# Raw weights for the first two image tiles with a mean row at eviction, a late gather, a text part padded to 128 rows and a re-ordered closing stage

**Profiler page.** The page is one execution under the profiler, slowest core; times in us unless marked ns, Lnnn a source line. Parts: engine busy times, 40 slices in busy tenths (PEclk is TensorE's granted clock), DMA queues, the critical chain, the costliest instruction groups (busy, mean ns, idle before and its releaser), DMA issues.

```text
span 86.1 us, 1862 instructions; the slowest of 8 cores (83.7 to 86.1 us)
## 1 busy us (share of the span) xinstructions
PE 75.2 (87%) x766; PEld 48.6 (56%) x766; DVE 36.6 (43%) x117; ACT 30.1 (35%) x57; POOL 27.2 (32%) x34
## 2 busy tenths in 40 slices
PE   5999459998999999960899999997968999999970
PEld 5986324454388766530567664775535455987430
DVE  0300359188580789599562031230047906320061
ACT  0600230030544905040504554553443825307600
POOL 2150000300300050599999998400000002760000
PEclk9999985899999999999999999999999999999999
DMA  0689898899970000000000000000000000000003
GB/s 6 169 220 144 75 119 139 257 306 386 315 307 5 4 0 8 0 0 0 0 8 0 0 0 0 8 0 4 8 0 0 0 0 0 8 0 0 0 0 126
DMA packets 2810, 5.64 MB, mean 65 GB/s; under 512 B 457, under 2 KB 1233, under 8 KB 2674
## 3 DMA queue, kind: packets, MB, share of 16 engines
q1 hardware_dynamic: 2464, 5.32, 24.0%
q0 software_dynamic: 48, 0.13, 1.5%
q10 hardware_dynamic: 290, 0.07, 0.5%
HBM read 5.25 MB, written 0.27 MB: 64 GB/s over the span
## 4 chain that ended last, share of the span: by engine, by line
PE 51%; DMA 17%; DVE 13%; issue 9%; ACT 3%; SPq 2%; POOL 2%; DVEq 0%; POOLq 0%
DMA xh<-in_xrow 17%; PE ps L815 8%; PE ps L905 5%; PE ps L1052 4%; PE ps L910 3%; DVE sc L607 3%; PE ps L1102 3%; PE ps L931 3%; PE ps L831 2%; ACT kphi L446 2%; PE ps L764 2%; PE ps L1098 2%; PE ps L1023 2%; POOL rs L353 2%; PE ps L1071 2%
## 5 line engine op out<-in xcount | busy, mean ns | idle before, releaser
L815 PE MATMUL ps<-wkv,xT 128*128 128x512 f32 x32 | 16.9, 654 | 0.8 <-DVE wkv L553 0.8
L446 ACT ACTIVATE kphi<-ps 128x1024 f32<-128x1024 f32 (+1 forms) x9 | 9.2, 1027 | 14.8 <-PE ps L910 14.8
L353 POOL TENSOR_TENSOR rs<-vw,mhalf 128x2 f32<-128x2 f32 (+1 forms) x5 | 3.4, 674 | 27.2 <-DVE vw L601 27.2
L362 POOL TENSOR_TENSOR ksum<-ksum,kphi 128x1024 f32<-128x1024 f32 (+1 forms) x5 | 10.8, 2170 | 0.7 <-ACT kphi L446 0.3
L815 PEld LDWEIGHTS ps<-wkv,xT 128*128 128x128 f32 x32 | 6.0, 205 | 6.6 <-issue 3.9
L764 PE MATMUL ps<-ones 128*128 128x128 f32 x46 | 8.9, 350 | 1.0 <-POOL ones L336 1.0
L764 PEld LDWEIGHTS ps<-ones 128*128 128x128 f32 x46 | 7.9, 254 | 2.2 <-issue 1.2
L616 DVE SCALAR_TENSOR_TENSOR kvt<-ps,sc,bkv 128x512 f32<-128x512 f32 x8 | 5.8, 749 | 5.5 <-PE ps L815 5.4
L390 POOL TENSOR_TENSOR rs<-ve,mhalf 128x1 f32<-128x1 f32 (+1 forms) x3 | 1.7, 561 | 18.2 <-DVE ve L739 18.2
L905 PE MATMUL ps<-orf,ks 32*128 32x128 f32 x128 | 5.8, 296 | 0.6 <-ACT kphi L446 0.6
L905 PEld LDWEIGHTS ps<-orf,ks 32*128 32x128 f32 x128 | 4.3, 185 | 3.4 <-issue 2.2
(11 more groups left out here) (129 smaller groups left out, 113.7 us busy)
## 6 DMA issues: line engine op xcount, KB each, us to landing
restw<-in_rest_w SPq DMA_DIRECT2D x1, 1220.0 KB, 9.6
xT<-in_xcol SPq DMA_DIRECT2D x4, 256.0 KB, 11.4
xh<-in_xrow SPq DMA_DIRECT2D x4, 256.0 KB, 9.3
kvw<-in_kv_w SPq DMA_DIRECT2D x1, 512.0 KB, 8.3
qryw<-in_qry_w SPq DMA_DIRECT2D x1, 384.0 KB, 6.9
outw<-in_out_w SPq DMA_DIRECT2D x1, 384.0 KB, 6.7
out<-res SPq DMA_DIRECT2D x2, 128.0 KB
tokw<-in_tok_w SPq DMA_DIRECT2D x1, 129.5 KB, 2.6
```

The source lines that it names most:

```text
L353: nc.gpsimd.tensor_tensor(rs[:, cols], vw[:, 1, cols], mhalf[:, cols], ALU.pow).then_inc(rstd_ready, 1)
L362: nc.gpsimd.tensor_tensor(ksum[0:r], a, kphi[0:r, slot(g), :, :, 0:P], ALU.add).then_inc(ksum_ready, 2 if before == 1 else 1)
L446: nc.scalar.activation(by_pair, ps[0:r, S_BANK:S_BANK + PPH, 0:KD * P].rearrange("p j (k m) -> p j k m", k=KD), ACT.Exp).then_inc(phi_read ...
L815: ins = nc.tensor.matmul(ps[:, rotation_bank(e), 0:2 * D], halves(xT_chunk(CHUNK_OF[g]))[:, k, tile_cols(g)], wkv[:, k, :], start=k == 0, ...
```

**Old kernel.**

| what | value |
|---|---|
| time, 3 runs | 88.09 us median, 88.04 to 89.12 |
| profiled execution | 87.88 us, span 86.1 us on the slowest core (83.7 to 86.1) |
| PE busy | 75.2 us, 87% of the span |
| DVE, ACT, POOL busy | 36.6, 30.1, 27.2 us |
| chain that ended last | PE 51%, DMA 17% (the rows of x), DVE 13%, issue 9% |
| granted TensorE clock | 0.5 of full in the slice around 14 us, 0.8 in its two neighbours, 0.9 or more elsewhere |
| feed-forward on PE (L1098, then L1102) | 2.05 us, then 2.62 us |

**Task.**

```python
# x (2,1,1024,256), x_txt (2,32); D = 256, 16 heads of 16, 64 random features, rank 64, FF 1024
e  = tanh(x @ W1 + b1) @ W2 + b2
h  = (x * softmax(e over the axis of size 1)).sum(axis=1)
h  = concat([h, one_hot(x_txt) @ w_txt])                       # 1024 image + 32 text tokens
n  = layernorm(h)
q, k, v = split(n @ Wq.T + bq), split(n @ Wk.T + bk), split(n @ Wv.T + bv)
phi = lambda y: (exp(y @ orf.T / d_k**.25 - sum(y*y) / (2*sqrt(d_k))) + 1e-6) / sqrt(64)
num = phi(q) @ (phi(k).T @ v);  den = phi(q) @ sum(phi(k))
h  = h + (num / den) @ Wo.T + bo
n2 = layernorm(h)
out = h + gelu((n2 @ U1) @ V1 + b1) @ U2 @ V2 + b2
```

**Change tried.** The first two image tiles are multiplied with the weights as loaded, not with the centred ones. `mean_rows` builds, for each of the two tiles, the row `bias - D * mean * scale * mean_weight`, and the eviction adds that row where it added the bias. TensorE's first projection now stands ahead of the mean of the weights, and VectorE centres the second half of the weights behind the two evictions. Five of the sixteen `keep_busy` matmuls of the start are gone.

The same diff does more. The gather of the text rows is issued by GpSimd behind the last rows of x. The centring of U1 moves behind the eviction of the last projected tile, its mean has a bank of its own, and the query mean no longer shares a wait with it. The text tile of the closing stage has 128 rows in place of 8 on TensorE (`att`, `uT`, `hb`, `rs2` are padded with constants). The residual of tile 0 is placed ahead of the transposed sums. The second bias is added in PSUM by TensorE (`add_bias`) and no longer by GpSimd, the last projection accumulates on the residual in the same bank, and ScalarE evicts one of the three output tiles. The seven `keep_busy` matmuls of the closing stage are gone. The feed-forward runs with four banks in place of seven, its up and down matmuls mixed.

```diff
+RAW_TILES = [0, 1]
 CHUNK_TILES = [[0, 1], [2, 3], [4, 5], [6, 7]]
...
-        att = sb("att", [P, KD, N2])
+        att = sb("att", [P, KD, TILES2 * P])
...
-        KVT_BANK, DEN_BANK, NUM_BANK = [1, 2], [6, 7], [4, 5]
-        R_BANK, X2_BANK, P_BANK, ROOT_BANK = [0, 3, 1], [2, 6, 7], 4, 5
-        F_BANK, U_BANK, Y2_BANK = [0, 3, 1, 2, 6, 7, 4], 5, [3, 1, 2]
-        IDLE2_BANK, IDLE3_BANK = 5, 2
+        KVT_BANK, DEN_BANK, NUM_BANK = [4, 5], [6, 7], [4, 5]
+        R_BANK, X2_BANK, P_BANK, ROOT_BANK = [1, 2, 0], [3, 6, 7], 4, 5
+        F_BANK, U_BANK = [3, 6, 7, 4], 5
+        U1_BANK = 2
...
-            pool.wait_ge(ids_safe, 1)
-            nc.gpsimd.indirect_dma_start(
-                out=xh[:, TXT_TILE, :], out_offset=None, in_=emb,
-                in_offset=bass.IndirectOffsetOnAxis(ap=idu[:, 0:1], axis=0)).then_inc(txt_gathered, 16)
...
+            nc.gpsimd.memset(att[:, :, N2:TILES2 * P], 0.0)
+            nc.gpsimd.memset(uT[:, N2:TILES2 * P], 0.0)
+            nc.gpsimd.memset(rs2[:], 1.0).then_inc(pool_set, 1)
+            nc.gpsimd.memset(hb[:, TILES2 - 1, :], 0.0).then_inc(pool_set, 1)
...
+            def gather_txt():
+
+                pool.wait_ge(ids_safe, 1)
+                pool.wait_ge(x_in[CHUNKS - 1], 16)
+                nc.gpsimd.indirect_dma_start(
+                    out=xh[:, TXT_TILE, :], out_offset=None, in_=emb,
+                    in_offset=bass.IndirectOffsetOnAxis(ap=idu[:, 0:1], axis=0)).then_inc(txt_gathered, 16)
...
             rstd(1)
+            gather_txt()
             rstd(2)
             rstd("txt")
             rstd(3)
...
-            pool.wait_ge(rest_in, 16)
-            for t in range(TILES2):
-                r = ROWS2[t]
-                pool.wait_ge(y_copied, t + 1)
-                nc.gpsimd.tensor_tensor(yb[0:r, t, :], y2[0:r, t, :], b2r[0:r, :], ALU.add).then_inc(yb_ready, 1)
...
+            act.wait_ge(y_done, 2)
+            nc.scalar.activation(res[:, 1, :], ps[:, R_BANK[1], 0:D], ACT.Copy).then_inc(fin_ready[1], 1)
...
+            def mean_rows():
+
+                cols = chunk_cols(0)
+                dve.wait_ge(bias_ready, 1)
+                dve.wait_ge(mean_done, 1)
+                then(nc.vector.scalar_tensor_tensor(out=mean_part[:], in0=mv[:, cols, 0], scalar=-float(D), in1=sc[:, cols], op0=ALU.mult, op1=ALU.mult))
+                for g in RAW_TILES:
+                    ins = nc.vector.scalar_tensor_tensor(out=mean_row[:, g, :], in0=ps[:, MEAN_BANK, 0:2 * D], scalar=mean_part[:, g:g + 1], in1=bkv[:],
+                                                         op0=ALU.mult, op1=ALU.add)
+                then(ins)
...
-                    if g == 0:
-                        dve.wait_ge(bias_ready, 1)
-                    ins = nc.vector.scalar_tensor_tensor(out=kvt[:, g, :], in0=ps[:, bank, 0:2 * D], scalar=sc[:, g:g + 1], in1=bkv[:],
-                                                         op0=ALU.mult, op1=ALU.add)
+                    ins = nc.vector.scalar_tensor_tensor(out=kvt[:, g, :], in0=ps[:, bank, 0:2 * D], scalar=sc[:, g:g + 1],
+                                                         in1=mean_row[:, g, :] if g in RAW_TILES else bkv[:], op0=ALU.mult, op1=ALU.add)
...
             logits(0)
-            centre(0)
             weights(0)
-            centre(1)
             image_statistics(0)
             scales(0)
-            image_statistics(1)
+            centre(0)
             scaled(0)
+            mean_rows()
             project(("kv", 0))
             project(("kv", 1))
+            centre(1)
+            image_statistics(1)
             logits(1)
...
             project(("kv", 5))
-            add_halves(u1_sum, u1, rest_in, u1_added)
             centre_queries()
-            centre_u1()
             project(("txt", 8))
             project(("q", 0))
             project(("q", 1))
             project(("kv", 6))
             project(("kv", 7))
+            add_halves(u1_sum, u1, rest_in, u1_added)
             query_eps(0)
+            centre_u1()
...
-            for t in range(TILES2):
+            for t in (0, 2):
                 r = ROWS2[t]
-                dve.wait_ge(yb_ready, t + 1)
                 dve.wait_ge(y_done, t + 1)
-                nc.vector.tensor_tensor(res[0:r, t, :], ps[0:r, Y2_BANK[t], 0:D], yb[0:r, t, :], ALU.add).then_inc(fin_ready[t], 1)
+                nc.vector.tensor_copy(res[0:r, t, :], ps[0:r, R_BANK[t], 0:D]).then_inc(fin_ready[t], 1)
...
                     pe.wait_ge(centred, 2 * KD)
-                    pe.wait_ge(u1_centred, KD)
...
                 for k in range(KD):
-                    pe.wait_ge(centred, k + 1)
-                    ins = nc.tensor.matmul(ps[:, rotation_bank(e), 0:2 * D], halves(xT_chunk(CHUNK_OF[g]))[:, k, tile_cols(g)], wkv[:, k, :],
+                    if g in RAW_TILES:
+                        pe.wait_ge(kv_in, 16)
+                    else:
+                        pe.wait_ge(centred, KD)
+                    w = wkv_raw if g in RAW_TILES else wkv
+                    ins = nc.tensor.matmul(ps[:, rotation_bank(e), 0:2 * D], halves(xT_chunk(CHUNK_OF[g]))[:, k, tile_cols(g)], w[:, k, :],
                                            start=k == 0, stop=k == KD - 1)
...
-            keep_busy(12 * P)
+            keep_busy(8 * P)
             spread_bias()
-            keep_busy(2 * P)
+            keep_busy(P)
             hidden(0)
             keep_busy(2 * P)
             energies(0)
+            project(0)
             pe.wait_ge(warm_set, 1)
             mean_of(wkv_sum, wkv_added, ps[:, MEAN_BANK, 0:2 * D]).then_inc(mean_done, 1)
-            project(0)
             hidden(1)
...
             query_mean()
-            u1_mean()
             turn(5)
...
+            def residual(t):
+
+                pe.wait_ge(hb_ready, t + 1)
+                nc.tensor.matmul(ps[:, R_BANK[t], 0:D], idn[:], hb[:, t, :], start=True, stop=False, skip_group_check=True)
+
             score(6)
             pe.wait_ge(ksum_ready, len(POOLED))
             key_sums(ksum, P, True, False)
+            u1_mean()
             score(7)
             sums(6)
             key_sums(kphi[:, slot(6)], P, False, False)
             qproj(1)
             sums(7)
             key_sums(kphi[:, slot(7)], P, False, True)
-
-            def residual(t):
-
-                r = ROWS2[t]
-                nc.tensor.matmul(ps[0:r, R_BANK[t], 0:D], idn[0:r, 0:r], hb[0:r, t, :], start=True, stop=False, skip_group_check=True)
+            residual(0)
...
+            pe.wait_ge(phi_ready, len(SCORES))
             turn_sums(0, 1)
             turn_sums(1, 0)
...
-            pe.wait_ge(hb_ready, 3)
-            for t in range(TILES2):
-                residual(t)
+            pe.wait_ge(u1_centred, KD)
+            residual(1)
+            pe.wait_ge(kvm_ready, 2)
+            residual(2)
...
-                ins = nc.tensor.matmul(ps[0:ROWS2[t], R_BANK[t], 0:D], att[:, k, own_cols(t)], wo[:, k, :],
-                                       start=False, stop=k == KD - 1, skip_group_check=True)
+                ins = nc.tensor.matmul(ps[:, R_BANK[t], 0:D], att[:, k, whole_cols(t)], wo[:, k, :],
+                                       start=False, stop=False, skip_group_check=True)
...
+            def add_bias(t):
+
+                pe.wait_ge(rest_in, 16)
+                pe.wait_ge(y_copied, t + 1)
+                nc.tensor.matmul(ps[:, R_BANK[t], 0:D], idn[:], b2r, start=False, stop=False, skip_group_check=True)
...
-            keep_busy(P, IDLE2_BANK)
             turn_y(0)
             turn_y(1)
-            keep_busy(P, IDLE2_BANK)
+            add_bias(0)
             low_rank(0)
             turn_y(2)
             low_rank(1)
             low_rank(2)
-            keep_busy(3 * P, IDLE2_BANK)
-            for t in range(TILES2):
-                spread_root(t)
-            keep_busy(2 * P, IDLE3_BANK)
+            spread_root(0)
+            spread_root(1)
+            spread_root(2)
+            add_bias(1)
+            add_bias(2)
...
             pe.wait_ge(pr_ready, 1)
-            for i in range(FT):
-                if i >= len(F_BANK):
-                    pe.wait_ge(gelu_ready, i - len(F_BANK) + 1)
+            for i in range(4):
                 up(i)
-            for i in range(FT):
+            pe.wait_ge(gelu_ready, 1)
+            down(0)
+            pe.wait_ge(gelu_ready, 2)
+            up(4)
+            up(5)
+            down(1)
+            pe.wait_ge(gelu_ready, 4)
+            up(6)
+            up(7)
+            down(2)
+            down(3)
+            for i in range(4, FT):
                 pe.wait_ge(gelu_ready, i + 1)
                 down(i)
             for t in range(TILES2):
                 pe.wait_ge(u_ready, min(t + 1, 2))
-                nc.tensor.matmul(ps[0:ROWS2[t], Y2_BANK[t], 0:D], uT[:, own_cols(t)], v2, start=True, stop=True).then_inc(y_done, 1)
```

(49 more changed lines are left out.)

**After the run.** Change in run time: -2.3%.

The changed kernel takes 86.01 us (median of 5 runs, 85.93 to 90.87) against 88.09 us. The ratio to the kernel before is 0.9765 with a 95% interval of 0.9733 to 0.9797: 2.1 us faster. Ratios and intervals leave out runs in which the cores of one die ran longer at a lower granted clock (90.87 us here) and runs over 1.5% above the fastest of their kernel. 84.9 us with a range of 83.3 to 87.2 us was forecast, so the time lies in the range; the terms of the sum behind it do not all hold.

The account below looks back on a forecast made before the run. TensorE was taken to bound the kernel, losing time in three places where it waits for another engine. Savings of 0.6 + 2.0 + 0.8 = 3.4 us, less 0.2 us, took 88.09 us to 84.9 us, range 83.3 to 87.2.

Parts of the forecast that it names:

- the start: Head: raw weights let the projection begin near 10 us and the eviction near 17 us; 0.6 us saved (0 to 1.4).
- the middle: TensorE's 2.98 us stand for U1's sum, before the query weights are centred: moving U1 away saves 2.0 us.
- the end: Closing stage: filler removal and earlier residual save about 1.6 us, some 0.8 us is given back; net 0.8 us.
- new waits: Allowance of 0.2 us, subtracted from the 3.4 us saved at start, middle and end together.
- the gap at 8 to 10 us: Head: how low the clock is in this new gap sets the start's saving within 0 to 1.4 us.
- rival with the late gather: Text gather, issued late among 2 MB of weights, lands some 4 us too late, holding VectorE; with low starting clock about 89 us.
- all losses: Closing stage: bias matmuls, wider text tile and feed-forward on four banks give back some 0.8 us.

**Why the prediction's total held and two of its terms did not.**

The forecast was 84.9 us: 0.6 us saved at the start, 2.0 us in the middle and 0.8 us at the end, less 0.2 us for new waits, 3.2 us in all; measured were 2.1 us. The main cause of the measured gain is that the centring of U1 (the sum of its halves, its mean, the subtraction) no longer stands where TensorE waits for it: this move alone on the kernel before took the time from 88.06 to 84.25 us (ratio 0.9547, interval 0.9453 to 0.9641), more than the whole change gives. What takes 2.5 to 3.0 us of it back is the part that gives the change its name, the raw weights for the first two tiles: with everything else changed and the five filler matmuls of the start kept, the kernel took 82.46 us without raw weights and 85.44 us with them.

**The start was wrong in sign.** The forecast saw that raw weights let the first projection begin near 10 us and that two more rows of 0.7 us and a later centring stand against it, and booked 0.6 us saved. The projection did begin 1.9 us earlier, but the eviction is bound by VectorE, which now has the two mean rows (1.41 us) in front of it and, behind it, the second centring, for which the third tile's projection waits. Added alone to the kernel before, raw weights cost 1.8 to 2.7 us (89.90 and 90.74 against 88.06 us). The step that failed is the reading of one core's rows as the kernel's. The second chunk's statistics were held by a load until 17.53 us on core 2, the slowest of the profiled execution; that wait was what the new order was to save. On core 0 of the same execution it isn't there. Core 0 before:

```profile
...
14.74 0.75 DVE L569 BATCH_NORM_STATS2 st<-xh 128x6 f32<-128x256 f32 x2
...
16.01 0.75 DVE L616 SCALAR_TENSOR_TENSOR kvt<-ps,sc,bkv 128x512 f32<-128x512 f32 x1
...
17.47 1.88 PE L815 MATMUL ps<-wkv,xT 128*128 128x512 f32 x4
...
21.22 0.73 PE L905 MATMUL ps<-orf,ks 32*128 32x128 f32 x16
```

and core 0 of the changed kernel:

```profile
...
14.84 1.41 DVE L625 SCALAR_TENSOR_TENSOR mean_row<-ps,mean_part,bkv 128x512 f32<-128x512 f32 x2
...
16.29 1.41 DVE L634 SCALAR_TENSOR_TENSOR kvt<-ps,sc,mean_row 128x512 f32<-128x512 f32 x2
...
18.43 1.96 PE L837 MATMUL ps<-wkv,xT 128*128 128x512 f32 x4 [0.84 <-DVE wkv L563]
...
22.26 0.73 PE L927 MATMUL ps<-orf,ks 32*128 32x128 f32 x16
```

The load is in by 14.74 us with no idle time ahead of it, the third tile's projection begins at 17.47 us before and at 18.43 us after, and the first score is 1.04 us later. To this come 0.4 us in front of the text tile's projection: VectorE, now later than TensorE's first score by 0.5 us, makes TensorE wait 1.75 us for the sixth image tile's eviction, where without raw weights it waits 1.34 us. Together that is about the 1.5 us by which the median core's span differs with and without raw weights (81.5 and 80.0 us). The rest falls on the cores that end last: with raw weights these had spans of 84.0 and 83.6 us and a granted clock of 0.50 for a time in the head, and one of them also waited 2.53 us for a load of x; without them the slowest core had 80.8 us, and no core had such a spell.

**The filler of the start was left out of the sum.** The forecast named a low clock only in the gap at 8 to 10 us, and at the start as a part of its rival with the late gather. What came was another thing: on five of eight cores TensorE was still at half pace for the bias matmuls at 4.70 us (2.07 us against 1.12 us), and on the two that ended last it ran the raw projection at that pace too (3.76 against 1.96 us). There VectorE waited 2.28 us for the mean of the weights, which TensorE computes behind that projection. With the five fillers put back no core took over 1.51 us for the bias matmuls or over 1.98 us for the first projection, and the time was 85.44 us, ratio 0.9658 (0.955 to 0.9766) against 0.9765 (0.9733 to 0.9797). So some 0.6 to 0.9 us may belong to the filler; the intervals overlap, so the times don't show it. The granted clock reads 1.00 in all that time; the durations show what it doesn't. The Trainium skill, "TensorE: Matmul & The Clock Gate", Part 1, says that the array runs at 1.2 GHz cold and at 2.4 GHz when busy, and warns that traced clock events have been seen to be unreliable; durations twice as long beside a reading of 1.00 agree with both.

**The middle was right in mechanism and too small in size.** U1's sum took 1.74 us beside GpSimd's work and TensorE stood still 2.98 us for it; 2.0 us were booked for its removal. With the move alone the wait shrank to 1.3 us, and from the first score to the text projection 2.35 us were gained on seven of eight cores. What was not in the sum is the clock: after that wait the granted clock fell to its 1.2 GHz level on five of the eight cores, which cost four of them 1.6 us (22.7 against 21.1 us for the work up to the key-value sums). The forecast read the slowest core, which had no spell there, and so it couldn't see this one. The whole move measured 3.8 us; how much of the 1.5 us above the shorter wait is the clock isn't settled, as the profiled execution's slowest core gained 2.4 us from the wait and 1.1 us from a head that the move leaves as it was. The sum of 128 columns took 1.74 us next to GpSimd's feature sums, ending 0.15 us behind one of them, and 0.69 us in its new place. The Trainium skill, "SBUF — State Buffer", section "Who interferes with whom", says that a VectorE instruction with two SBUF inputs contends with a GpSimd instruction that reads SBUF, and one with at most one such input does not. By that rule the two operations that centre the query weights, with one operand in PSUM, are free beside GpSimd, and the trace agrees: 0.74 us for both on core 1 of the changed kernel, while GpSimd was at work on a feature sum, and the slow sum with its two operands in SBUF agrees as well.

**The end was right in sign and too small in size.** 0.8 us were booked. Against the U1 move alone, the kernel with the new closing stage and late gather but no raw weights is 1.6 us faster by the ratios (0.9547 to 0.937, intervals of one hundredth each side), and no gain from the gather's place shows; the trace of the change shows 1.2 us. Of it the stretch up to `pr` gave 2.2 us, more than the 1.6 us booked, and the feed-forward on four banks took 1.2 us back, where 0.8 us were booked for all losses.

**The rival, a gather that lands too late, did not come.** In the changed kernel it landed 3.4 to 4.4 us after its issue; on core 1 it was issued at 24.61 us, well ahead of the text statistics at 31.54 us. With the gather issued early in the kernel without raw weights, the time was 82.32 us against 82.46 us: no cost or gain of its place shows in the times.

Put together from the ratios: -4.0 us (U1), -1.6 us (closing stage), +2.5 us (raw weights), +0.9 us (short filler), -2.2 us in all. Each of these is the difference of two neighbours in one chain of kernels that ends at the changed one, so the sum gives the measured 2.1 us, but for rounding, by construction and is no check on the parts. The total lay within the range by luck, because the errors ran against each other: for the start 0.6 us saved were forecast and 3.4 us were spent, 4.0 us to the worse, while the middle gave 2.0 us and the end 0.8 us more than was booked.

Left open: how the part of the raw weights' cost that falls on the slowest cores divides between spells of low clock, late loads and VectorE's longer chain. With TensorE's waits in the head filled the spells went in the profiled execution, and the time fell by 0.9 us by the medians (85.44 to 84.51 us) and 0.5 us by the ratios, intervals overlapping.

**What to carry to other kernels.**

Before a wait is booked as a gain, look at it on all cores: a load that holds the slowest core of one execution may hold no other, and a reordering that is paid on every core then buys nothing. A spell of low clock can be absent from the slowest core and present on five others. Work that starts earlier on one engine (TensorE in the head) was worth nothing here, because the engine behind it (VectorE) got more work. A wait of TensorE (3 us here) cost its length and, on five of eight cores, a spell at half the clock behind it; removing it was worth 3.8 us, where it took 2.35 us off the stretch in which it stood. Fillers at the start are to be judged by the durations on every core: with five of them gone, two cores ran their first projection at half pace.

**What the runs showed of the hardware.**

The granted clock of a stretch read 1.00 while matmuls took twice their time: on core 1 of the changed kernel the four matmuls of a tile's projection took 3.76 us at 10.71 us and 1.88 us at 16.82 us, both with a granted clock of 1.00. When TensorE came to full pace at the start differed from core to core with the same instructions: in the changed kernel three cores had it for the bias matmuls at 4.5 to 4.7 us, three for the first projection at 10.4 to 10.6 us, and two still lacked it there. A spell of low granted clock came behind a 2.98 us wait of TensorE on five of eight cores, and behind a 1.31 us wait in the same place on none. An indirect gather of 128 rows took 7.7 to 13.5 us to land when issued at 4 us, beside the big loads of the start, and 3.4 to 6.1 us when issued at about 20 us or later.
